# Grouped softmax sums shuffled in place in PSUM, the bias step and a run of transposes moved in the prologue, and new order lists

## What was changed

The shuffle step of G (SW) has a new order and no odd_sums buffer. Before: shuffle the contexts' half of the bank into rec, shuffle the sums' half into odd_sums, copy odd_sums into rec on the odd half rows, copy the sums' half over the contexts' half on the odd rows. Now: shuffle into rec, do the copy inside the bank, shuffle the second half of the bank in place, and copy it from the bank into rec, each one waiting for the one before.

In the prologue TensorE transposes the identity 24 times into the last ring bank before its first real work; the BO step stands ahead of the first PO instead of the first PT, and on VectorE ahead of its first PO; the prepared masks of C and G's weight order come after the first and the second MX. Three column loads go from ScalarE's queue to SyncE's, behind the context tiles, and ScalarE loads its exponential table ahead of its five bias rows. The order lists of all five engines are others; excerpts of two engines' lists are shown.

```diff
@@ PE_ORDERS, first list, first words @@
-LN01a KP0Sa QP0Sa LN01b V0Sa SC0S0a LN11a ET1 V0Sb ET0 KP1Sa QP0Sb KP0Sb KP1C SC0S0b PT0S00 KP0C V1G PO0S0 V0C
-PT0S10 OP0Sa V1Sa PO0S1 V1C LN02a OP0Sb QP0Ca SC0C0a QP1Sa LN02b LN11b V0G QP0Cb QP1Sb KP1G SC0C0b KP1Sb KP0G
+LN01a KP0Sa QP0Sa LN01b V0Sa SC0S0a ET0 KP0Sb QP0Sb LN11a V0C ET1 SC0S0b KP1Sa PT0S00 V0Sb KP0C PO0S0 KP1C
+PT0S10 V1C OP0Sa PO0S1 V1Sa LN11b OP0Sb LN02a V1G QP0Ca QP1Sa LN02b SC0C0a QP0Cb KP0G SC0C0b KP1G SC1S0a V0G
@@ PE_ORDERS, second list (the repeated one), the lines that differ most @@
-SC1C0 PT0G10 PT0G11 PO0G0 PO0G1 KP0S V0S SC0S0 PT1C10 OP0G PT1C00 PO1C1 PO1C0 V1G KP0G V0C ET1 OP1C PT0S00
-PT0S10 PO0S0 PO0S1 V1C LN13 OP0S H12 H10 H11 H13 LN02 Y10 QP0C Y11 SC0C0 Y12 Y13 V0G XT1 ET0 QP1G PT0C00 SC1G0
+SC1C0 PT0G10 PT0G11 PO0G0 PO0G1 KP0S V0S SC0S0 PT1C10 OP0G PT1C00 PO1C1 PO1C0 KP0G V1G ET1 V0C PT0S00 OP1C
+PT0S10 PO0S0 PO0S1 V1C LN13 OP0S H11 H10 H13 H12 LN02 Y10 QP0C Y11 SC0C0 Y12 Y13 V0G XT1 ET0 QP1G PT0C00 SC1G0
@@ DVE_ORDERS, second list: its first words move to the end of the lists before @@
-SW1G0 PO1G0 MX1G10 SC1S10 ST01 SC1S00 MX1S10 MX1S00 SW1G1 PO1G1 Y0 OP1G ST14 SC0G01 SC0G00 PO1S1 PO1S0 MX0G00
+SC1S00 MX1S10 MX1S00 SW1G1 PO1G1 Y0 ST01 OP1G ST14 SC0G01 SC0G00 PO1S0 PO1S1 MX0G00 OP1S ST12 SC0G11 SC0G10
...
@@ -227,17 +228,17 @@
 
 def build(nc, io, out):
     turns = io["x"].shape[0] * SEQ // (NSTREAM * TOK)
-    PE = program(PE_ORDERS, turns, SC="RB", PT="BO")
+    PE = program(PE_ORDERS, turns, SC="RB", PO="BO")
     DVE = program(DVE_ORDERS, turns, SC="RB")
-    masks = DVE.index((("RB", 0), 0)) + 1
-    DVE.insert(next(n for n in range(masks, len(DVE)) if DVE[n][0][0] != "SC"), (("BO", 0), 0))
+    DVE.insert(next(n for n in range(len(DVE)) if DVE[n][0][0] == "PO"), (("BO", 0), 0))
     ACTS, POOL, SP = (program(order, turns) for order in (ACT_ORDERS, POOL_ORDERS, SP_ORDERS))
     HALVED = {(whole(step), tile) for steps in (PE, DVE, ACTS, POOL, SP) for step, tile in steps if step != whole(step)}
     JOBS = [(step, tile, job, taker) for step, tile in PE for job, taker in jobs_of(step)]
     BANK = {entry[:3]: n % RING for n, entry in enumerate(JOBS)}
     SCORES = [(step, tile) for step, tile in PE if step[0] == "SC"]
     FIRST = {"DVE RB": DVE.index(next(e for e in DVE if e[0][0] == "RB")),
-             "DVE BO": DVE.index(next(e for e in DVE if e[0][0] == "BO")),
+             "DVE C": [n for n in range(len(DVE)) if DVE[n][0][0] == "MX"][0] + 1,
+             "DVE G": [n for n in range(len(DVE)) if DVE[n][0][0] == "MX"][1] + 1,
              "POOL SC": POOL.index(next(e for e in POOL if e[0][0] == "SC"))}
 
     with ExitStack() as ctx:
@@ -317,7 +318,6 @@
         vb = [{a: sb(f"vb{s}{a}", NB, VWIDTH[a]) for a in "SCG"} for s in both]
         ones_of = sb("ones", 32)
         rec = [sb(f"rec{s}", SUB, D) for s in both]
-        odd_sums = [sb(f"odd_sums{s}", D) for s in both]
         cT = [sb(f"cT{s}", KC, TOK) for s in both]
         res = [sb(f"res{s}", SUB, D) for s in both]
         su = [sb(f"su{s}", SLOTS, UNIT) for s in both]
@@ -377,7 +377,8 @@
         finished = made("result_ready", POOL, "FN")
         reciprocal = made("reciprocal_ready", ACTS, "PO")
         act_link = made("act_to_itself", ACTS, "PO")
-        dve_link = made("dve_to_itself", DVE, "ST", "MX", "SW")
+        dve_link = [Signal(sem(f"dve_to_itself{s}"), [(*e, n) for e in DVE if e[0][0] in ("ST", "MX", "SW") and e[0][1] == s
+                                                      for n in range(2 if e[0][0] == "SW" else 1)]) for s in both]
         swapped = made("grouped_sums_in_place", DVE, "SW")
         chosen = made("grouped_contexts_in_place", DVE, "SW")
         pool_link = [Signal(sem(f"pool_to_itself{s}"), [(*e, n) for e in POOL if e[0][0] in ("ST", "FN") and e[0][1] == s
@@ -452,6 +453,9 @@
             load(ein, e_v, e_loaded, 0, 0)
             weight("w_ao", w_ao[:], io["w_ao"])
             load(ein, e_v, e_loaded, 1, 0)
+            column("cols_C", col_q["C"], io["b_q"])
+            column("cols_C", col_k["C"], io["b_kv"][0:D])
+            column("cols_M", col_1, io["b1"])
             weight("w_co", w_co[:], io["w_co"])
             weight("w_kv", w_kv[:], io["w_kv"])
             for k in range(KC):
@@ -521,16 +525,13 @@
             column("cols_S", col_k["S"], io["b_qkv"][D:2 * D])
             column("cols_1", col_ln[1][0], io["ln1_s"])
             column("cols_1", col_ln[1][1], io["ln1_b"])
+
+            act.wait_ge(s_const, 1)
+            nc.scalar.preload_act_table_set("natural_log_exp_and_others")
+            nc.scalar.activation(first_exp[:], ones1[:, 0:1], ACT.Exp)
             for tile, src in ((row_v["S"], io["b_qkv"][2 * D:3 * D]), (row_v["C"], io["b_kv"][D:2 * D]),
                               (row_vn, io["bv"]), (row_kn, io["bk"]), (row_qn, io["bq"])):
                 row("rows", tile, src)
-            column("cols_C", col_q["C"], io["b_q"])
-            column("cols_C", col_k["C"], io["b_kv"][0:D])
-            column("cols_M", col_1, io["b1"])
-
-            act.wait_ge(s_const, 1)
-            nc.scalar.preload_act_table_set("natural_log_exp_and_others")
-            nc.scalar.activation(first_exp[:], ones1[:, 0:1], ACT.Exp)
 
             seen = set()
 
@@ -779,9 +780,10 @@
                     pre(dve.tensor_copy(row_q[0:1, :].rearrange("p (j g d) -> p j g d", j=4, d=8),
                                         row_qn[0:1, :].rearrange("p (g j d) -> p j g d", j=4, d=8)))
                     dve.sem_inc(s_rowed, 1)
-                if at == FIRST["DVE BO"]:
+                if at == FIRST["DVE C"]:
                     dve.wait_ge(s_load["cols_C"], 16 * 2)
                     masked_keys("C")
+                if at == FIRST["DVE G"]:
                     dve.wait_ge(s_load["g_q"], 16)
                     for k in range(KC):
                         pre(dve.tensor_copy(g_q[:, k, :].rearrange("p (j g d) -> p j g d", j=4, d=8),
@@ -791,7 +793,7 @@
                 def link(ins):
 
                     ins.then_inc(dve_link[s].sem, 1)
-                    wait(dve, dve_link, s, step, tile)
+                    wait(dve, dve_link, s, step, tile, 0)
 
                 parts = halves(step)
 
@@ -856,15 +858,16 @@
                 elif kind == "SW":
 
                     a, t = step[2:]
-                    if swapped[s].count[step, tile] > 1:
-                        dve.wait_ge(swapped[s].sem, swapped[s].count[step, tile] - 1)
                     wait(dve, filled, s, ("PO", *step[1:]), tile, "o")
                     b = bank(("PO", *step[1:]), tile, "o")
                     odd = headmask[2][:, 1:2].bitcast(mybir.dt.uint32).to_broadcast([P, D])
-                    dve.stream_shuffle(rec[s][:, t, :], b[:, 0:D], SWAP)
-                    link(dve.stream_shuffle(odd_sums[s][:], b[:, D:2 * D], SWAP))
-                    dve.copy_predicated(rec[s][:, t, :], odd, odd_sums[s][:]).then_inc(swapped[s].sem, 1)
+                    dve.stream_shuffle(rec[s][:, t, :], b[:, 0:D], SWAP).then_inc(dve_link[s].sem, 1)
+                    wait(dve, dve_link, s, step, tile, 0)
                     dve.copy_predicated(b[:, 0:D], odd, b[:, D:2 * D]).then_inc(chosen[s].sem, 1)
+                    wait(dve, chosen, s, step, tile)
+                    dve.stream_shuffle(b[:, D:2 * D], b[:, D:2 * D], SWAP).then_inc(dve_link[s].sem, 1)
+                    wait(dve, dve_link, s, step, tile, 1)
+                    dve.copy_predicated(rec[s][:, t, :], odd, b[:, D:2 * D]).then_inc(swapped[s].sem, 1)
                 elif kind == "PO":
                     a, t = step[2:]
                     if a == "G":
@@ -897,6 +900,10 @@
         @block.tensor
         def _(pe):
 
+
+            pe.wait_ge(s_prepool, 2)
+            for n in range(24):
+                nc.tensor.transpose(ring[RING - 1][:, 0:P], ident[:], ident[:])
             pe.wait_ge(s_const, 1)
             seen = set()
 
```

More of the change, by code:

```diff
@@ L71 @@
-PT0C10 LN11 PO0C0 PO0C1 SC1G1 V1S OP0C PT1G00 PT1G01 QP1S KP1S LN03 PO1G0 H03 PT1G11 SC1S0 H02 H01 H00 PT1G10
-KP1G Y00 Y01 PO1G1
-""", """
[L74 to L82, removed]
@@ L83 @@
-PT1G11 PO1G1 OP1Ga OP1Gb
+LN01a KP0Sa QP0Sa LN01b V0Sa SC0S0a ET0 KP0Sb QP0Sb LN11a V0C ET1 SC0S0b KP1Sa PT0S00 V0Sb KP0C PO0S0 KP1C
+PT0S10 V1C OP0Sa PO0S1 V1Sa LN11b OP0Sb LN02a V1G QP0Ca QP1Sa LN02b SC0C0a QP0Cb KP0G SC0C0b KP1G SC1S0a V0G
+QP1Sb ET0 KP1Sb PT0C00 V1Sb SC1S0b PO0C0 ET1 PT0C10 PO0C1 V0C PT1S00 OP0Ca OP0Cb PT1S10 PO1S0 PO1S1 LN03a OP1Sa
+LN03b OP1Sb H00 H02 H01 H03 Y00 Y01 Y02 Y03 LN12a XT0 QP1Ca QP0G LN01 LN12b SC0G0 KP0C QP0S SC1C0a PT0G00 SC0G1
+KP0G V0S QP1Cb PT0G01 KP0S PT1C00 PO0G0 SC1C0b PO1C0 PT0G10 SC0S0 PT0G11 OP1Ca PT1C10 PO0G1 PO1C1 V1C OP1Cb
@@ new lines @@
+LN13a V0G PT0S00 OP0G PT0S10 PO0S0 PO0S1 LN13b ET0 H11 OP0S H10 H12 H13 LN02 Y10 QP0C Y11 SC0C0 Y12 Y13 XT1 QP1G
+LN11 PT0C10 SC1G0 V1S PT0C00 SC1G1 PO0C1 PO0C0 KP1S PT1G01 OP0C PT1G00 QP1S KP1G SC1S0 LN03 PT1G11 PO1G0 H00 H02
+H03 H01 PT1G10 Y00 Y01 PO1G1
+""", """
```

(68 more changed lines are left out.)

33 lines of the change are left out of this document (15 added, 18 removed).

## The program it belongs to

```
x = x + attention_S(layernorm1(x)) @ w_ao + b_ao        # q, k, v = ln @ w_qkv + b_qkv
x = x + attention_C(layernorm2(x), ctx) @ w_co + b_co   # masked by multiply and offset
x = x + gelu(layernorm3(x) @ w1 + b1) @ w2 + b2
x = layernorm4(x + attention_G(x, ctx) @ Wo + bo) * gamma + beta   # additive mask
attention = softmax(q @ k.T * scale, masked) @ v        # v carries a bias as well
```

## Baseline

| | before |
|---|---|
| median of three runs | 972.62 us (972.3 to 973.75) |
| profiled execution, its own time | 972.0 us |
| profiled span | 970.1 us |
| TensorE busy | 899.9 us (93%) |
| VectorE busy | 678.8 us (70%) |
| ScalarE busy | 654.5 us (67%) |
| GpSimd busy | 384.1 us (40%) |
| mean granted TensorE clock | 0.98 |
| BO on TensorE, 12 matmuls, in the chain that ended last | 2.80 us |
| TensorE's wait for the bias rows ahead of RB | 1.8 us |

### Its profile

How to read it: one execution, slowest core, us unless ns; L and a number is a source line. 1 busy time by engine, 2 the same in 40 slices (tenths; PEclk the granted TensorE clock), 3 DMA queues, 4 the chain that set the end, 5 groups by cost and what they waited for, 6 DMA issues and landing times.

```text
span 970.1 us, 27661 instructions
## 1 busy us (share of the span) xinstructions
PE 899.9 (93%) x11726; PEld 743.0 (77%) x11726; DVE 678.8 (70%) x1042; ACT 654.5 (67%) x1454; POOL 384.1 (40%) x507
## 2 busy tenths in 40 slices
...
DMA packets 30755, 22.20 MB, mean 23 GB/s; under 512 B 14503, under 2 KB 29866, under 8 KB 30634
## 3 DMA queue, kind: packets, MB, share of 16 engines
...
## 4 chain that ended last, share of the span: by engine, by line
PE 77%; ACT 9%; DVE 8%; issue 4%; POOL 2%; DMA 1%; DVEq 0%; POOLq 0%; ACTq 0%
PE ring L943 25%; PE ring L1107 11%; PE ring L1045 9%; PE ring L1090 8%; PE ring L1009 6%; PE scores L1034 6%; PE ring L934 3%; PE ring L1076 3%; PE ring L1066 3%; PE ring L1080 2%; ACT kbd0S L591 1%; DVE mx L853 1%; DVE su L854 1%; DVE cT L875 1%; DVE su L844 1%
## 5 line engine op out<-in xcount | busy, mean ns | idle before, releaser
L853 DVE TENSOR_REDUCE mx<-su 128x16 f32<-128x1024 f32 x128 | 154.9, 1210 | 26.7 <-POOL su L725 26.1
L854 DVE TENSOR_TENSOR su<-su,mx 128x1024 f32<-128x1024 f32 x128 | 168.3, 1315 | 4.4
L611 ACT ACTIVATE su<-ring 128x512 f32<-128x512 f32 x256 | 137.2, 601 | 49.8 <-PE ring L1045 49.1
L1045 PE MATMUL ring<-ident,su 128*128 128x128 f32 x1024 | 137.1, 281 | 19.2 <-DVE su L854 9.7
L1045 PEld LDWEIGHTS ring<-ident,su 128*128 128x128 f32 x1024 | 118.0, 144 | 38.8 <-DVE su L854 22.6
L725 POOL TENSOR_TENSOR su<-su,off_c 128x1024 f32<-128x1024 f32 x32 | 77.2, 2429 | 134.5 <-DVE su L844 134.5
L725 POOL TENSOR_TENSOR su<-su,off_s 128x1024 f32<-128x1024 f32 x32 | 75.5, 2366 | 128.8 <-DVE su L844 128.6
L943 PE MATMUL ring<-zT,w 128*128 128x256 f32 (+1 forms) x576 | 117.9, 359 | 1.5 <-ACT zT L572 1.1
L1107 PE MATMUL ring<-w,su 128*128 128x256 f32 x512 | 118.6, 382 | 0.0
L943 PEld LDWEIGHTS ring<-zT,w 128*128 128x128 f32 x576 | 99.1, 190 | 16.1 <-ACT zT L572 2.8
L1107 PEld LDWEIGHTS ring<-w,su 128*128 128x128 f32 x512 | 95.0, 190 | 13.7 <-issue 1.0
...
## 6 DMA issues: line engine op xcount, KB each, us to landing
...
```

The costliest lines, as they stand in the source:

```text
L611: nc.scalar.activation(su[s][:, SLOT[step[2:]], n * 512:(n + 1) * 512], bank(step, tile, f"p{n}")[:], ACT.Exp).then_inc(by_act[s].sem, 1)
L853: link(dve.tensor_reduce(top, v, AX.X, ALU.max))
L854: dve.tensor_tensor(v, v, top.unsqueeze(2).to_broadcast([P, 16, SEQ]), ALU.subtract).then_inc(shifted[s].sem, 1)
L1045: last = nc.tensor.transpose(b[:, c * P:(c + 1) * P], su[s][:, SLOT[step[2:]], lo:lo + P], ident[:])
```

## Timing with the edit

The kernel now needs 0.91% less time.

The kernel after takes 963.24 us (median of four runs, 962.65 to 963.76) where the kernel before takes 972.96 us on the same chip: a ratio of 0.9909, interval 0.9891 to 0.9926. Run once more on a second chip, where the kernel before takes 970.23 us, it takes 962.00 us, a ratio of 0.9923 (0.9906 to 0.9939). The profiled execution took 962.65 us, its span is 960.7 us.

What follows compares the result with a forecast made beforehand. TensorE was taken to bound the repeated turns, busy 730.8 of 754.0 us, with VectorE not the bound. The terms 2 + 3 + 1 + 1.5 = 7.5 us off 972.6 gave about 965 us, range 957 to 973 us.

Steps and rivals of the forecast that it cites:

- The bias step: Prologue: moved behind the first exponentials' transposes, its 2.8 us fill part of TensorE's 4.1 us row-maxima wait; about 3 us gained.
- ScalarE gets the sums no earlier: Shuffle step: the chain from filled bank to sums goes from 1.64 to about 1.75 us plus two more links.
- the 2 us that the lighter VectorE and the lists were given: TensorE's waits in the middle: lighter VectorE and new lists together take 2 us off the 8.0 us that cT costs.
- Column loads, earlier bias rows and the other list: Loads off ScalarE's queue, bias rows TensorE waited 1.8 us for, and the other list: 1 us more gained.
- The new lists: Middle of the kernel: counted with the lighter VectorE for 2 us together off TensorE's waits for cT.
- The 24 early transposes: Prologue: free within an 8.7 us TensorE wait; granted clock 1.00 instead of 0.86 gives up to 4.2 us, counted 1.5 us.
- The slower outcome: Ahead of the reciprocals: 0.2 us extra latency in each of 32 contexts, 6.4 us, gives 979 us; slower by over 0.2%: 0.12.

## Afterwards

### Why the prediction was right in its time and partly wrong in its reasons

Two parts of the change make the gain, and they weigh about the same: the place of the bias step and the new shuffle step. On the old lists the late bias step alone took 0.49% off (ratio 0.9951), and both together, without the rest of the change, 0.99% (0.9901), where the whole change took 0.77 to 0.91% off (0.9923 and 0.9909 in two series). With the bias step alone put back the kernel rose to 0.9991 of the time before, about 7 to 8 us; with the old shuffle step alone put back, to 0.9988, about 6 to 8 us.

The bias step held the prologue. In the kernel before, VectorE's list had the three bias sums ahead of the first row maximum. Those sums need TensorE's bias matmuls, which need output weights and spread rows and stood in turn behind the second half of the scores. VectorE's timeline of the kernel before:

```profile
30.62 0.42 DVE L815 TENSOR_TENSOR bias_o_S<-bias_o_S,ring 128x256 f32<-128x256 f32 x1 [6.11 <-PE ring L973]
...
32.92 1.22 DVE L853 TENSOR_REDUCE mx<-su 128x16 f32<-128x1024 f32 x1 [0.24 <-DVE bias_o_G L815]
```

and TensorE's:

```profile
35.45 1.97 PE L1045 MATMUL ring<-ident,su 128*128 128x128 f32 x8 [4.11 <-DVE su L854]
37.22 3.62 PE L943 MATMUL ring<-eT,w_kv 128*128 128x256 f32 x8
```

VectorE idled 6.1 us, the first row maximum started at 32.9 us, and the first transposes of probabilities at 35.5 us. In the kernel after they start at 25.2 and 29.0 us. While TensorE waited these 4.1 us, its granted clock fell to 1.2 of 2.4 GHz, for 6.8 us from 34.1 us on. The same matmuls take 1.04 and 1.96 us in the kernel after, at 29.0 and 30.9 us, so the low clock cost 2.6 us on top of the wait.

- Forecast 965 us, 7.5 us off, with 957 to 973 us as the range; measured 963.24 us, 9.7 us off, and 8.2 us off in a second series. Total and direction fit, but several terms do not.
- The bias step was put at 3 us, as filling part of a 4.1 us wait of TensorE with 2.8 us of matmuls. The direction was right, the size too small and the mechanism only half seen: the term measured 4.8 us alone and 7 to 8 us when undone. The bias step did not stand beside the 4.1 us wait, it made it: on VectorE it held a row maximum that was ready, and without it the whole wait went, the low clock behind it too, and the first transposes came 6.4 us earlier. The step was read from TensorE's row of waits only.
- "ScalarE gets the sums no earlier" was the step that failed, and with it the 2 us that the lighter VectorE and the lists were given. It was reckoned with the mean of 740 ns for the old copy. Hardly a copy took that: in the kernel before the median is 450 ns, and nine of 32 take 1.0 to 2.0 us (0.7 to 2.6 us with the new lists), those that start while GpSimd runs an add on SBUF; each ends 0.3 us after that add. So in most places the sums now come 0.6 us later (1.86 us from the first shuffle to the sums in place, against 1.28), and in the few with a long copy up to 1.5 us earlier. With one such copy of 2.57 us TensorE waited 3.16 us for the product behind it, with the new step 1.56 us, and its next eight matmuls took 2.02 us instead of 1.13, as the granted clock had fallen to 1.2 GHz. The new shuffle step is worth 0.5% with the old lists (about 4.9 us: 0.9951 to 0.9901), and 0.65 to 0.8% with the new ones (0.9988 against 0.9909 and 0.9923). The Trainium skill, "SBUF — State Buffer", section "Who interferes with whom", says that a VectorE instruction with two SBUF inputs contends with a GpSimd instruction that reads SBUF, and that one with at most one SBUF input, outside the two-port modes, does not. The traces agree: the old copy (mask and data in SBUF) has a maximum of 2566 ns, the new one (mask in SBUF, data in PSUM) 461 ns, under the same GpSimd add.
- The 2 us were given to the repeated turns, and there is nearly nothing there: 555.5 us for five turns before, 554.8 and 554.0 after, and 554.4 with the old shuffle step put back. One copy a turn was stretched to 1.43 us there, and no cost of it shows in these lengths; that TensorE had other work queued is the likely reason. The cost lay outside: with the old step put back the first 200 us, up to the third residual sum of the MLP, took 3.0 to 4.4 us more, and the last 208 us, behind the thirteenth, 1.5 to 2.2 us more.
- Column loads, earlier bias rows and the other list were put at 1 us, with TensorE's wait of 1.8 us for those rows. That wait did not shrink: it is 2.5 us in the kernel after, and the matmuls that spread the rows start at 16.8 us, 0.1 us earlier than before. The loads and the earlier exponential table were not run alone, so what they give stays open.
- The new lists were counted as a gain. By themselves they make the kernel slower, 975.78 us against 969.84, and the late bias step and the new shuffle step on the old lists reach 959.73 us against 970.23, no worse than the whole change at 962.00 us in the same series (ratios 0.9901 and 0.9923, intervals overlapping). They bring more overlap of row-max subtractions (two SBUF inputs as well) with GpSimd: the median stays at 1.22 us, but 23 of 128 are over 1.4 us instead of 19, all of them under a GpSimd instruction, and the mean is 1406 ns instead of 1315. Behind the thirteenth MLP sum TensorE waits 9.1 us for this subtraction with the new lists, and 5.1 us with the old lists and the same two parts.
- The 24 early transposes were put at 1.5 us through the granted clock. Without them the kernel took 964.65 us instead of 962.00, with intervals that touch. The clock did not stay up, as the prediction had it: it still fell to 1.2 GHz for 6.8 to 10.2 us in the first 25 us, and for 6.8 us without them. One low stretch came earlier, where TensorE waits anyway. The size may fit; the reason is not shown.
- The slower outcome (979 us, a longer chain ahead of the reciprocals on the path in every context) did not come, though the longer chain did: it is 0.6 us longer in most contexts, three times what was feared. The repeated turns, with 20 of the 32, take no longer for it.

That the sum came out is luck: two terms too small (bias step, shuffle) and one of the wrong sign (lists) made up for each other.
